# Attention tail in pairs of tiles, per-tile statistics for the last row group, FFN keys in four parts, similarities one tile ahead

## Chip, cores and metric

One Trainium2 chip, 8 cores, one launch. The metric is the device time of the slowest core, in microseconds (us). Every core runs the same program on its own copy of the inputs, rolled so that the core's own batches come first.

## What is computed

A gated cross-attention block followed by a product-key mixture of experts (PEER). Cut to what matters:

```
Q, K, V = layernorm(x) @ Wq.T, ctx @ Wk.T, ctx @ Wv.T          # 16 heads of 8
s = Q K.T / sqrt(8) + bias by position; masked where mask == 0
e = exp(s - max(s));  a = e / (1.0 + sum(e));  x = x + tanh(g0) * ((a V) @ Wo.T)
z = layernorm(x)                                               # every row of x
xn = batchnorm(z over all 8192 rows) * gamma + beta
q = xn @ w_q.T;  sim = q . keys (2 x 8 heads x 32);  top 8 of each half, top 8 of the 64 sums
o = gelu(z . key_in[idx]) * softmax(score);  out = x + tanh(g1) * sum(o * key_out[idx])
```

The statistics of the batchnorm need every row, so every core computes the attention of all 64 tiles of 128 rows (T = 64) and the second stage for its own 8 tiles only (OWN = 8).

## The kernel before, in words

Attention runs over 64 tiles, in 16 groups of four (g = k // 4, s = k % 4). Five engines each run an in-order program written out by hand: one function `step(k)` each for TensorE (L967), VectorE (L1208) and ScalarE (L738), a loop over groups for GpSimd (L562) and one for the DMA queue on SyncE (L422). Semaphores tie them together; the order of calls inside each `step` is the schedule.

For tile k: TensorE computes `scores(k)`, which begins with two matmuls that put the mask term into PSUM banks 3 and 4 (L902) and goes on with 16 for Q times K (L908). VectorE takes the maximum (L1212) and subtracts it into SBUF (`shifted_scores`, L1189, two halves). ScalarE takes the exponential (L766). One step later TensorE transposes it (`probs_T`, L918) and ScalarE copies it out (L761). Two steps later comes `values` (L930: 16 fp32 matmuls into bank 7, with a column of ones in V that yields the sum), then `attended` on VectorE (add 1, L1195; reciprocal, L1197; multiply, L1200). Three steps later `attn_turn` (L937) and `attn_out` (L722), four steps later `attn_wo` (L942, one fp32 matmul, two records), `residual` (L1205) and the row statistics of the new x (`x2_stats`, L1110). These last ones, one tile at a time, are the attention tail.

GpSimd, once for each group: mean, variance and inverse root of the row statistics (`ln_variance`, `ln_root`, L474 to L500), `normalise_z(g - 2)` and `normalise_x(g + 3)` (both L508), the low halves `q_low` (L521), `k_low` (L525), `c_low` (L529), and `mask_term(g + 1)` (L535), which turns the int32 mask into a bf16 operand. It is in-order. Its next iteration starts when `ln_variance(g + 1)` has the statistics of all tiles to 4g - 5 (L471). TensorE's `scores(4g)` waits for `mask_term(g)` (L898) and for the Q and K operands of the group (L897), which make a round trip through DRAM on the SyncE queue (`q_to_dram`, `k_to_dram`, `k_operands`, `q_operands`, L349 to L383).

After tile 63: the last residuals, `ffn_keys` (L950: 16 fp32 matmuls), the last group's root and normalisation on GpSimd and VectorE, `z_turn(15)` (L890), its statistics (L1146), the batchnorm chain (L1242 to L1251), then `normed(0)` (L799), the first similarity (L1043) and the second stage, where VectorE's top-8 instructions run back to back (L1326 to L1348), with `expert_in` (L1013) and the Gelu (L810) beside them.

Of the kernel before, what the change touches and what calls it, by code (L numbers as in the profile page):

```python
# [14 lines left out]
P = 128  # L15
# [22 lines left out]
RING = 3  # L38

# [16 lines left out]
CTX_W_SCALE = 2.0 ** 6  # L56
K_SCALE = QK_SCALE / (CTX_SCALE * CTX_W_SCALE)
# [51 lines left out]
def gated_block(nc, x, ctx_T, kpos, mask_T, g_x, g_f, wq_T, wk_T, wv_T, wo_T, gamma, beta, w_ffn, keys_T,  # L109
# [10 lines left out]
    with es:  # L120
# [10 lines left out]
        idb = sb("idb", [P, P], BF16)  # L131
# [5 lines left out]
        bn = sb("bn", [P, 8])  # L137
        z_stats = sb("z_stats", [P, NG, 6])
# [11 lines left out]
        ln_b = sb("ln_b", [P, 2 * G4])  # L150
        minus_half = sb("minus_half", [P, 1])
# [52 lines left out]
        den = carve([P, H])  # L204
        aT = carve([P, P])
# [13 lines left out]
        WvP = zcarve([P, 2, D], F16)  # L219

# [48 lines left out]
        attn_T, attn_T_sb, wo_ok, x2_ok = (sem(n) for n in ("attn_T", "attn_T_sb", "wo_ok", "x2_ok"))  # L269
# [12 lines left out]
        oh_ok = sem("oh_ok")  # L282
        fold_ps = sem("fold_ps")
# [10 lines left out]

        def of_unit(ap, gi):

            return ap[:, Q32 * gi:Q32 * gi + Q32].rearrange("p (u k) -> p u k", k=PACK)

        def wo_place(i):

            return PS[:, 7, 2 * P:3 * P] if i < T - 4 else PS[:, 4, 0:P]
# [149 lines left out]
        def _(pool):  # L451
            pool.memset(idf, 0.0).then_inc(ids, 1)
            pool.memset(idb, 0.0).then_inc(ids, 1)
            pool.memset(idh, 0.0).then_inc(ids, 1)
            pool.wait_ge(ids, 3)
            for m in (idf, idb, idh):
                pool.affine_select(out=m, in_=m, compare_op=ALU.not_equal, fill=1.0, base=0,
                                   pattern=[[-1, P]], channel_multiplier=1).then_inc(ids, 1)

            pool.memset(minus_half, -0.5).then_inc(ids, 1)  # L460
            for par in range(2):
                pool.memset(Qp[par].rearrange("p g c s t -> p (g c s t)").bitcast(F32), 0.0).then_inc(zeros, 1)
# [52 lines left out]
            def normalise_z(g):  # L515
                wait(pool, z_T, g - 1)
                normalise(znb[g % 2], g, z_stats_at(g), range(G4) if g < NG - 1 else range(2), zn_ok)
# [13 lines left out]
            def mask_term(g):  # L531
# [3 lines left out]
                pool.tensor_scalar(mb[g % 2], maskI[:, n % MASK_SLOTS, at:at + G4], 0.0, MASKED, ALU.is_equal,  # L535
                                   ALU.mult).then_inc(mask_ok, 1)

            pool.wait_ge(ids, 7)
# [23 lines left out]
            for g in range(NG + 2):  # L562
                if g >= 1:
# [3 lines left out]
                    ln_root(g + 1)  # L567
                if g >= 2:
                    normalise_z(g - 2)
                if g + 2 < NG:  # L570
                    q_low(g + 2)
                if g + 3 < NG:
                    normalise_x(g + 3, range(0, 2))
                if g + 2 < NG:
                    k_low(g + 2)
                if g + 3 < NG:
                    normalise_x(g + 3, range(2, G4))
                if g + 1 < NG:
                    mask_term(g + 1)
                if g + 3 < NG:  # L580
                    c_low(g + 3)
                number_table(g)
            pool.wait_ge(iota_ok, TABLE_PIECES + 2)
# [88 lines left out]
        def _(act):  # L672
# [41 lines left out]
            def z_out(g):  # L714
                if g < OG:
                    wait(act, z_stat, g + 1)
                    act.activation(ZT[:, GT * g:GT * g + GT], PS[:, 1, :], ACT.Copy).then_inc(z_sb, 1)

            def attn_out(i):
                wait(act, attn_T, i + 1)  # L720
                wait(act, wo_ok, i)
                act.activation(aT, PS[:, 0, 0:P], ACT.Copy).then_inc(attn_T_sb, 1)  # L722
# [15 lines left out]
            def step(k):  # L738
                g, s = divmod(k - 1, G4)
# [3 lines left out]
                elif k <= T + G4:  # L743
                    if s == 0 and g + 2 < NG:
                        q_high(g + 2)
                    if s == 1 and g + 2 < NG:
                        k_high(g + 2)
                    if s == 2 and g + 2 < NG:
                        v_out(g + 2)
                    if s == 2 and g + 3 < NG:  # L750
                        c_high(g + 3)
                    if s == 3 and g + 3 < NG:
                        x_out(g + 3)
                    if s == 3 and g >= 2:
                        z_out(g - 2)
# [12 lines left out]
                if 3 <= k < T + 3:  # L768
                    attn_out(k - 3)
# [6 lines left out]
            act.wait_ge(bn_ok, 1)  # L776
# [25 lines left out]
            normed(0, 0)  # L802

# [9 lines left out]
            def select(g, first=False, second=False, last=False):  # L813
                for k in range(G4):
                    i = G4 * g + k
                    if not (last and k == G4 - 1):
                        normed(i + 1, (k + 1) % 2)
                    wait(act, sim_ps, i + 1)
                    wait(act, idx_ok, i - 1)
                    act.activation(sim[k % 2].rearrange("p a h k -> p (a h k)"), PS[:, k % 2, :], ACT.Copy).then_inc(sim_sb, 1)  # L820
                    if first:
                        for m in range(4 * k, 4 * k + 4):
                            gelu(m)
                    if k == 1 and not first:
                        exponentials(g - 1)
                        if not second:
                            lists_out(g - 2)

            select(0, first=True)
            select(1, second=True, last=True)  # L830
# [17 lines left out]
        def _(pe):  # L848
            pe.wait_ge(ids, 6)
# [605 lines left out]
```

## Time and profile before

| | us |
|---|---|
| median of 3 runs | 444.18 (443.62 to 444.82) |
| the profiled execution | 444.02 |
| its span, first to last instruction, slowest core | 441.9 |
| spans of the 8 cores | 433.5 to 441.9 |
| busy: TensorE matmul / VectorE / ScalarE / GpSimd | 350.3 / 378.6 / 262.9 / 239.3 |

The 2.1 us between the span and the execution lie around the program. Attention takes the span to about 293 us, the seam with the batchnorm 293 to 317, the second stage the rest. In timelines a row gives start, busy time, engine, line, operation, operands and count; "[0.25 <-PE PS L908]" is idle time ahead of it and what ended it. An instruction may start while the one before it drains, so the distance from start to start, called its pitch here, is what it occupies of its engine.

### The profile page before, as it was taken

What the parts mean: (1) busy time and instruction counts of PE and PEld (TensorE: products, weight loads), DVE (VectorE), ACT (ScalarE), POOL (GpSimd) and SP (SyncE); (2) the same over time, 40 slices, a digit from 0 to 9 for tenths busy, and PEclk for the clock granted to TensorE, in tenths of its full rate; (3) what the DMA queues carried; (4) which work ended last, traced back from release to release, by engine and by line L of the source; (5) the groups of instructions that cost most, each with busy time, mean ns of one, the idle gap of its engine ahead of it and who ended that gap; (6) DMA issues with size and microseconds to landing.
All of it is one profiled execution on the core that took longest, in us unless ns stands there. A gap on an engine that the chain in (4) does not pass through costs nothing.

```text
span 441.9 us, 15057 instructions; the slowest of 8 cores (433.5 to 441.9 us)
## 1 busy us (share of the span) xinstructions
PE 350.3 (79%) x5684; PEld 287.4 (65%) x5684; DVE 378.6 (86%) x1305; ACT 262.9 (59%) x561; POOL 239.3 (54%) x495
## 2 busy tenths in 40 slices
PE   0468999999999998999999988888694131749885
PEld 0225787787887786787787877778472031639875
DVE  5448899998999999899999989973599999999972
ACT  2147888987888887888988885550474111311110
POOL 5841758887788878778778735425113654100000
PEclk9999999998899999999999999996699565657669
DMA  6546743854754764753553435400000000000000
GB/s 166 134 126 184 197 147 73 203 139 95 180 128 86 182 151 86 180 145 104 138 130 97 115 110 118 165 3 1 1 1 1 1 1 1 1 4 1 15 15 25
DMA packets 54487, 40.33 MB, mean 91 GB/s; under 512 B 7440, under 2 KB 46352, under 8 KB 54416
## 3 DMA queue, kind: packets, MB, share of 16 engines
q1 hardware_dynamic: 54416, 39.38, 35.4%
q8 instruction: 46, 0.75, 0.8%
q14 instruction: 25, 0.20, 0.2%
HBM read 29.92 MB, written 9.18 MB: 88 GB/s over the span
## 4 chain that ended last, share of the span: by engine, by line
PE 38%; DVE 30%; ACT 17%; issue 10%; POOL 2%; DMA 2%; SPq 0%; ACTq 0%; DVEq 0%; POOLq 0%
PE PS L918 8%; PE PS L930 8%; ACT AR L766 5%; DVE A L1269 5%; PE PS L942 4%; PE PS L862 4%; DVE AR L1339 4%; ACT AR L709 4%; ACT AR L761 4%; DVE AR L1189 3%; DVE AR L1212 3%; PE PS L902 2%; PE PS L870 2%; DVE AR L1326 2%; PE PS L1077 2%
## 5 line engine op out<-in xcount | busy, mean ns | idle before, releaser
L761 ACT ACTIVATE AR<-PS 128x512 f32<-128x512 f32 x128 | 69.6, 595 | 42.8 <-PE PS L918 42.3
L1212 DVE TENSOR_REDUCE AR<-PS 128x16 f32<-128x1024 f32 x64 | 77.7, 1214 | 9.8 <-PE PS L908 9.7
L1189 DVE TENSOR_TENSOR AR<-PS,AR 128x512 f32<-128x512 f32 x128 | 82.5, 686 | 2.2
L930 PE MATMUL PS<-AR 128*64 128x18 f32 x2048 | 72.3, 213 | 13.9 <-ACT AR L761 6.6
L930 PEld LDWEIGHTS PS<-AR 128*64 128x64 f32 x2048 | 66.7, 139 | 18.9 <-ACT AR L761 11.3
L766 ACT ACTIVATE AR<-AR 128x512 f32<-128x512 f32 x128 | 73.6, 631 | 0.0
L918 PE MATMUL PS<-idf,AR 128*128 128x128 f32 x512 | 68.4, 278 | 0.7 <-issue 0.7
L918 PEld LDWEIGHTS PS<-idf,AR 128*128 128x128 f32 x512 | 59.6, 144 | 1.0 <-issue 0.8
L508 POOL TENSOR_SCALAR AR<-X,ln_mean,ln_rstd 128x128 f32<-128x128 f32 x114 | 49.9, 449 | 1.7
L1269 DVE TENSOR_TENSOR A<-AR,iota 128x4096 f16<-128x4096 f16 x16 | 36.9, 2309 | 0.0
L839 ACT ACTIVATE AR<-PS 128x512 f16<-128x512 f32 x16 | 9.4, 595 | 41.0 <-PE PS L1058 41.0
L942 PE MATMUL PS<-AR 128*128 128x128 f32 x128 | 31.9, 332 | 2.2 <-DVE X L1205 0.7
L908 PEld LDWEIGHTS PS<-AR 64*128 64x128 f16 x1024 | 27.9, 113 | 6.9 <-issue 0.5
L535 POOL TENSOR_SCALAR AR<-AR 128x512 bf16<-128x512 int32 x16 | 31.2, 1953 | 1.4
L491 POOL TENSOR_TENSOR ln_pow<-ln_var,minus_half 128x8 f32<-128x8 f32 (+1 forms) x19 | 27.9, 1467 | 1.5
L908 PE MATMUL PS<-AR 64*128 64x64 f16 x1024 | 28.6, 195 | 0.0
L902 PE MATMUL PS<-idb,AR 64*128 64x512 bf16 x128 | 26.9, 398 | 1.7 <-DMA AR<-q_d 1.3
L1058 PEld LDWEIGHTS PS<-AR,A 64*128 64x128 f16 x1024 | 18.6, 114 | 14.8 <-DVE A L1269 12.4
L1058 PE MATMUL PS<-AR,A 64*128 64x16 f16 x1024 | 19.8, 176 | 10.3 <-DVE AR L1378 9.2
L1027 PE MATMUL PS<-idh,planes 128*128 128x128 f16 x80 | 8.1, 295 | 24.4 <-POOL planes L636 13.3
L870 PE MATMUL PS<-A 128*128 128x512 f16 x48 | 14.5, 416 | 15.0 <-DVE A L1161 12.0
L529 POOL TENSOR_TENSOR A<-AR,A 128x512 f16<-128x512 f32 x13 | 15.1, 1164 | 19.7 <-ACT AR L683 19.7
(132 smaller groups left out, 748.9 us busy)
## 6 DMA issues: line engine op xcount, KB each, us to landing
AR<-k_d SPq DMA_DIRECT2D x96, 64.0 KB, 3.1
AR<-q_d SPq DMA_DIRECT2D x96, 64.0 KB, 4.2
X<-in_x SPq DMA_DIRECT2D x8, 512.0 KB, 9.2
AR<-in_ctx_T SPq DMA_DIRECT2D x16, 256.0 KB, 5.6
AR<-in_mask_T SPq DMA_DIRECT2D x8, 512.0 KB, 6.8
k_d<-AR SPq DMA_DIRECT2D x16, 256.0 KB, 2.9
q_d<-AR SPq DMA_DIRECT2D x16, 256.0 KB, 3.6
AR<-kpos_d SPq DMA_DIRECT2D x16, 128.0 KB, 5.2
```

The costliest lines, as they stand in the source:

```text
L508: pool.tensor_scalar(dst[:, t, :], X[:, G4 * g + t, :], ln_mean[:, n % 2, i:i + 1], ln_rstd[:, n % 2, i:i + 1], ALU.add, ALU.mult).then_in ...
L761: act.activation(e_sb[:, 512 * n:512 * n + 512], PS[:, 5 + n, :], ACT.Copy).then_inc(e_T_sb, 1)
L766: act.activation(e[:, 512 * n:512 * n + 512], e[:, 512 * n:512 * n + 512], ACT.Exp, scale=1.0 / SCORE).then_inc(probs, 1)
L902: pe.matmul(PS[:, 3 + n, :].rearrange("p (h k) -> p h k", k=S), mb[par][r, t], idb[r, r].unsqueeze(1).broadcast_to([64, HG, S]), start=Tru ...
L908: last = pe.matmul(PS[:, 3 + n, S * h:S * h + S], Qp[par][r, h].rearrange("p c s t -> p (c s) t")[:, :, t], Kp[par][r, h, t], start=False, ...
L918: last = pe.transpose(PS[:, 5 + n, c * P:c * P + P], E[i % 2][:, 2 * p:2 * p + 2, :].rearrange("p h k -> p (h k)"), idf)
L930: last = pe.matmul(PS[64 * c:64 * c + 64, 7, 18 * p:18 * p + 18], ET[i % 2][:, p, 64 * c:64 * c + 64], Vt[g % VBUFS][:, t, c, p], start=Tr ...
L942: pe.matmul(wo_place(i), aT, WoT, start=True, stop=True).then_inc(wo_ok, 1)
L1058: last = pe.matmul(PS[:, 2 * (n % RING) + a, 2 * LO * t:2 * LO * t + 2 * LO], A[r, n % A_SLOTS, u, :, k], Bm[p % 2].rearrange("p u c l k - ...
L1189: dve.tensor_tensor(E[i % 2][:, hs, :], PS[:, 3 + n, :].rearrange("p (h k) -> p h k", k=S), rows(smax[:, hs], S), ALU.subtract).then_inc(s ...
L1212: dve.tensor_reduce(smax, PS[:, 3:5, :].rearrange("p b (h k) -> p (b h) k", k=S), AX.X, ALU.max).then_inc(max_ok, 1)
L1269: dve.tensor_tensor(A[:, n % A_SLOTS], of_unit(hi16[:, p], gi).unsqueeze(2).broadcast_to(shape), iota.unsqueeze(1).broadcast_to(shape), AL ...
```

## The change

`attended`, `attn_turn`, `attn_out`, `attn_wo` and `residual` work on pairs of tiles (pr), in alternating PSUM banks 7 and 0. The 1.0 of the denominator is put there by a matmul of an identity with a tile of ones. The transposed attention is split in two fp16 parts (`attn_low` on VectorE is new), so Wo becomes six fp16 matmuls a pair. The mask operand is 0 or 1 and the identity beside it holds -1e30. Steps change places on every engine. Core of the diff:

```diff
 # gpsimd
-                pool.tensor_scalar(mb[g % 2], maskI[...], 0.0, MASKED, ALU.is_equal, ALU.mult).then_inc(mask_ok, 1)
+                pool.tensor_scalar(mb[g % 2], maskI[...], 0.0, None, ALU.is_equal).then_inc(mask_ok, 1)
...
-            for g in range(NG + 2):
+            for g in range(NG + 1):
                 if g >= 1:
...
                     ln_variance(g + 1)
                     ln_root(g + 1)
-                normalise_z(g - 2); q_low(g + 2); normalise_x(g + 3, 0..1); k_low(g + 2); normalise_x(g + 3, 2..3)
-                mask_term(g + 1); c_low(g + 3)
+                normalise_x(g + 3); c_low(g + 3); q_low(g + 2); normalise_z(g - 2); k_low(g + 2); mask_term(g + 1)
+            pool.wait_ge(lv_ok, 1)
+            pool.tensor_tensor(last_pow, last_var, minus_half.broadcast_to([P, G4]), ALU.pow).then_inc(lp_ok, 1)
+            pool.wait_ge(lr_ok, 1)
+            wait(pool, z_T, NG - 2)
+            pool.tensor_scalar(znb[(NG - 1) % 2][:, 0, :], X[:, T - G4, :], last_mv[:, 0, 0:1], last_rstd[:, 0:1], ...)
 # scalar: q_high at s 0, z_out at s 1, k_high at s 2, x_out and v_out at s 3, c_high at s 1 behind the exponential
+                if s in (0, 2) and 4 <= k < T + 3:
+                    attn_out(k // 2 - 2)
 # tensor, step(k) behind scores(k)
+                if s == 0 and g >= 3:
+                    z_turn(g - 3)
+                if s == 0 and 4 <= k < T + 3:
+                    attn_turn(k // 2 - 2)
+                if s != 0 and 2 <= k < T + 2:
                     values(k - 2)
                 if 1 <= k < T + 1:
                     probs_T(k - 1)
+                if s == 0 and 2 <= k < T + 2:
+                    values(k - 2)
+                if s == 2 and 4 <= k < T + 3:
+                    attn_turn(k // 2 - 2)
+                if s in (1, 3) and 5 <= k:
+                    attn_wo((k - 5) // 2)
+                if k in (T, T + 1):
+                    ffn_keys(k - T)
+ # s 1: project_k(g + 2); s 2: project_v(g + 2), x_turn(g + 3); s 3: project_q(g + 3) (was s 0: project_q(g + 2))
             for k in range(T + 4):
                 step(k)
-            ffn_keys()
-            z_turn(NG - 1, 2)
+            ffn_keys(2)
+            ffn_keys(3)
+            expert_in(0)
+            z_turn(NG - 1)
 # vector
+            def attended(pr):
+                dve.wait_ge(av_ok, 2 * pr + 2)
+                dve.reciprocal(den, o[:, :, :, HD]).then_inc(den_ok, 1)
+                dve.tensor_tensor(attn, o[:, :, :, 0:HD], rows(den, HD), ALU.mult).then_inc(attn_ok, 1)
+            def attn_low(pr):
+                dve.scalar_tensor_tensor(aP[:, 1], PS[:, tail_bank(pr), 0:2 * P], ATTN_SCALE, aP[:, 0], ALU.mult, ALU.subtract)
 # step(k): reduce, attn_low (odd k), shifted_scores, residual and attended (odd k)
-                if 4 <= k:
-                    x2_stats(k - 4)
+                if s == 0 and g >= 3:
+                    z_statistics(g - 3)
+                if s in (0, 2) and 6 <= k <= T:
+                    for i in (k - 6, k - 5):
+                        x2_stats(i)
+                if s in (1, 3) and k >= T:
+                    for i in (k - 5, k - 4):
+                        last_row_stats(i)
```

`last_row_stats` runs bn_stats and bn_aggr for one of the last four tiles on VectorE, `last_variance` adds EPS, GpSimd takes the power, and `last_normalise` does three small VectorE steps and three of the four normalisations. The batchnorm chain behind the power has five links in place of six, two of them side by side. In the second stage ScalarE runs three Gelus ahead of the batchnorm's result and the rest three behind each tile, and TensorE issues similarity i + 2 once tile i has been copied out.

## Rows read from the trace of the kernel before

**Rows 1.** Windows, core 2, one group: us, busy and count by engine, clock, DMA share, GB/s.
```profile
199.54:215.66 16.12, 15.47 (x271) 12.98 (x272) 15.46 (x39) 14.21 (x32) 12.68 (x26) 1.00 0.51 137
```
**Rows 2.** Timeline of VectorE, tiles 40 and 41: start us, busy us, engine, line, operation.
```profile
198.94 0.68 DVE L1146 BATCH_NORM_STATS2 z_stats<-PS 128x6 f32<-128x512 f32 x1
199.54 1.21 DVE L1212 TENSOR_REDUCE AR<-PS 128x16 f32<-128x1024 f32 x1
200.78 1.29 DVE L1189 TENSOR_TENSOR AR<-PS,AR 128x512 f32<-128x512 f32 x2
201.99 0.34 DVE L1205 SCALAR_TENSOR_TENSOR X<-PS,gates,X 128x128 f32<-128x128 f32 x1
...
202.44 0.25 DVE L1197 RECIPROCAL AR<-AR 128x16 f32<-128x16 f32 x1
...
202.94 0.28 DVE L1110 BATCH_NORM_STATS2 ln_in<-X 128x6 f32<-128x128 f32 x1
...
203.66 1.23 DVE L1212 TENSOR_REDUCE AR<-PS 128x16 f32<-128x1024 f32 x1 [0.25 <-PE PS L908]
```
**Rows 3.** Timeline of TensorE, 202 to 215 us.
```profile
202.97 0.39 PE L902 MATMUL PS<-idb,AR 64*128 64x512 bf16 x2
...
204.59 0.49 PE L942 MATMUL PS<-AR 128*128 128x128 f32 x2
204.92 1.04 PE L918 MATMUL PS<-idf,AR 128*128 128x128 f32 x8
...
209.77 0.83 PE L879 MATMUL PS<-A 128*128 128x128 f16 x12
...
214.53 0.39 PE L902 MATMUL PS<-idb,AR 64*128 64x512 bf16 x2
```
**Rows 4.** Timeline of GpSimd, the iteration of group 10.
```profile
199.54 0.22 POOL L474 TENSOR_TENSOR ln_mean<-ln_in 128x8 f32<-128x8 f32 x1
...
204.15 1.74 POOL L508 TENSOR_SCALAR AR<-X,ln_mean,ln_rstd 128x128 f32<-128x128 f32 x4
205.86 1.16 POOL L521 TENSOR_TENSOR AR<-AR 128x512 f16<-128x512 f32 x1
...
211.07 1.95 POOL L535 TENSOR_SCALAR AR<-AR 128x512 bf16<-128x512 int32 x1
```
**Rows 5.** Groups of instructions on GpSimd, 130 to 260 us: count, busy us, mean ns.
```profile
L478 POOL TENSOR_SCALAR ln_mean<-ln_mean 128x8 f32<-128x8 f32 x7 | 1.8, 253 | 0.6
...
L480 POOL TENSOR_SCALAR ln_b<-ln_b 128x8 f32<-128x8 f32 x7 | 1.4, 197 | 0.6
```
**Rows 6.** The same view, 326 to 442 us.
```profile
L610 POOL TENSOR_SCALAR AR<-AR 128x256 f16<-128x256 uint16 x2 | 0.8, 405 | 5.7 <-DVE AR L1339 5.7
```
**Rows 7.** Timeline of VectorE: the maxima of tiles 8, 52 and 63.
```profile
66.70 1.21 DVE L1212 TENSOR_REDUCE AR<-PS 128x16 f32<-128x1024 f32 x1
...
247.67 1.21 DVE L1212 TENSOR_REDUCE AR<-PS 128x16 f32<-128x1024 f32 x1
...
290.72 1.21 DVE L1212 TENSOR_REDUCE AR<-PS 128x16 f32<-128x1024 f32 x1
```
**Rows 8.** Timeline of SyncE's DMA queue, 210 to 222 us.
```profile
210.20 0.33 SPq L357 DMA_DIRECT2D k_d<-AR  x1
...
217.60 3.83 SPq L381 DMA_DIRECT2D AR<-q_d  x6
```
**Rows 9.** Timeline of the seam, all engines.
```profile
302.42 6.87 PE L950 MATMUL PS<-A 128*128 128x32 f32 x32
...
306.56 0.60 DVE L1129 TENSOR_SCALAR AR<-X,ln_mean,ln_rstd 128x128 f32<-128x128 f32 x2 [3.19 <-POOL ln_rstd L500]
...
310.24 0.70 DVE L1146 BATCH_NORM_STATS2 z_stats<-PS 128x6 f32<-128x512 f32 x1 [3.08 <-PE PS L890]
```
**Rows 10.** Windows, core 2, the seam: columns as in rows 1.
```profile
302.00:314.00 12.00, 8.20 (x39) 7.80 (x38) 4.16 (x14) 0.96 (x2) 4.62 (x15) 0.50 0.00 0
```
**Rows 11.** Waits from 312 to 442 us: total us, times, longest.
```profile
DVE AR L1326 <- ACT AR L820: 4.0, 3, 3.4
```

More of the change, by code:

```diff
@@ L567, in _ @@
                     ln_root(g + 1)
+                if g + 3 < NG:
+                    normalise_x(g + 3, range(G4))
+                    c_low(g + 3)
+                if g + 2 < NG:
+                    q_low(g + 2)
                 if g >= 2:
@@ L811, in gelu, with sim_out @@
                                ACT.Gelu).then_inc(gel_sb, 1)
[L813 to L830, printed above, removed]
+            def sim_out(i):
+                wait(act, sim_ps, i + 1)
+                wait(act, idx_ok, i - 1)
+                act.activation(sim[i % 2].rearrange("p a h k -> p (a h k)"), PS[:, i % 2, :], ACT.Copy).then_inc(sim_sb, 1)
+            for m in range(EARLY):
+                gelu(m)
+            act.wait_ge(bn_ok, 1)
+            normed(0, 0)
+            normed(1, 1)
+            for i in range(OWN):
+                sim_out(i)
+                if i + 2 < OWN:
+                    normed(i + 2, i % 2)
+                for m in portion(i):
+                    gelu(m)
+                if i == G4 + 1:
+                    exponentials(0)
             picks_out(OG - 2)
@@ L925, in values @@
                 pe.wait_ge(v_sb, g + 1)
-                wait(pe, attn_ok, i)
-                wait(pe, x2_ok, min(i - 2, T - 4))
+                if i % 2 == 0:
+                    wait(pe, x2_ok, i // 2 - 1)
+                    pe.matmul(PS[:, tail_bank(i // 2), 0:2 * (HD + 1) * H].rearrange("p (n e) -> p n e", e=HD + 1)[:, :, HD],
+                              idh, ones, start=True, stop=False, skip_group_check=True)
+                at = (HD + 1) * H * (i % 2)
                 for p in range(HP):
@@ new lines, in attn_wo @@
+            def attn_wo(pr):
+                if pr == 0:
+                    pe.wait_ge(wkv_ok, 3)
+                pe.wait_ge(attn_lo, pr + 1)
+                for j in range(2):
+                    for of_a, of_w in PRODUCTS:
+                        last = pe.matmul(wo_place(pr)[:, P * j:P * j + P], aP[:, of_a, P * j:P * j + P], WoP[:, of_w],
+                                         start=(of_a, of_w) == PRODUCTS[0], stop=(of_a, of_w) == PRODUCTS[-1])
+                last.then_inc(wo_ok, 1)
@@ L953, in _, with ffn_keys @@
+            def ffn_keys(part):
+                if part == 0:
+                    pe.wait_ge(in_f, 32)
+                    pe.wait_ge(shifted, 2 * T)
+                for n in range(FH // 2 * part, FH // 2 * part + FH // 2):
+                    a, h = divmod(n, FH)
+                    last = pe.matmul(PS[:, 3, n * NK:n * NK + NK], wfn[:, n, :], keyT[:, a, h, :], start=True, stop=True)
+                if part == 3:
+                    last.then_inc(w2_ps, 1)
             pe.wait_ge(wkv_ok, 2)
@@ L1034, in picks_turn, with similarity @@
                 last.then_inc(picks_T, 1)
-            def sims(g):
-                for k in range(G4):
-                    i = G4 * g + k
-                    pe.wait_ge(xs_ok, i + 1)
-                    if i == 0:
-                        pe.wait_ge(w2_sb, 1)
-                    wait(pe, sim_sb, i - 1)
-                    pe.matmul(PS[:, k % 2, :], xs[k % 2], W2, start=True, stop=True).then_inc(sim_ps, 1)
-                    if g == 0:
-                        for m in range(4 * k, 4 * k + 4):
-                            expert_in(m)
+            def similarity(i):
+                pe.wait_ge(xs_ok, i + 1)
+                if i == 0:
+                    pe.wait_ge(w2_sb, 1)
+                wait(pe, sim_sb, i - 1)
+                pe.matmul(PS[:, i % 2, :], xs[i % 2], W2, start=True, stop=True).then_inc(sim_ps, 1)
             def place(n):
@@ L1078, in expert_out @@
                 last.then_inc(f_ps, 1)
-            sims(0)
-            sims(1)
+            for m in range(1, EARLY):
+                expert_in(m)
+            similarity(0)
+            similarity(1)
+            for i in range(OWN):
+                for m in portion(i):
+                    expert_in(m)
+                if i + 2 < OWN:
+                    similarity(i + 2)
             picks_turn(0)
```

251 lines of the change are left out of this document (133 added, 118 removed).

## The prediction

> **What bounds the kernel now.** I read the busy share by slice of time first: attention fills the span to about 293 us with VectorE and TensorE both at nine tenths. The window over one group of four tiles [rows 1] says the same: 16.12 us, of which TensorE 15.47, VectorE 15.46, ScalarE 14.21, GpSimd 12.68, at full clock. Then the timeline of VectorE over one tile [rows 2]. The maximum takes 1.24 us from start to start, the two subtractions 1.21, residual, add, reciprocal and multiply together 0.95, the row statistics 0.20, the z statistics 0.60; each starts 0.08 us before its predecessor's busy time ends. With x statistics (0.20) a group comes to 4 x (1.24 + 1.21 + 0.95 + 0.40) + 0.60 = 15.8 us: VectorE sets the pace and the other 0.3 is a wait for scores behind the Q projection. Last the timeline of GpSimd [rows 4], the one view that a busy share hides. Its iteration begins at 199.54, the mask operand of the next group is done at 213.02, and TensorE needs it for the scores at 214.53 [rows 3]. That path has 1.5 us to spare, on an engine that is idle a fifth of the time.
>
> **The tail in pairs.** VectorE: 128 more elements cost 0.13 us (1.21 for 1024 elements against 1.29 for two of 512, about 0.69 each, so 1.0 ns an element [rows 2]). A pair now costs 1.90. New: residual 0.39, reciprocal and multiply 0.50 + 0.09 + 0.13 = 0.72 (16 more values in the reciprocal cost between 0.02, at 1 ns each, and 0.25, all of the present time again; I take 0.09), and the added low part, priced as the residual, 0.39: 1.50. The saving is 0.40 a pair, 0.8 a group, so VectorE needs 15.0. TensorE: Wo now 0.33 a tile, 0.66 a pair; six fp16 matmuls at 0.83 / 12 make 0.41 [rows 3], the matmul of ones about 0.07, so it saves 0.2 a pair, and what it needs falls from about 15.1 to 14.8 (its busy time of 15.47 holds stretches in which it drains). ScalarE copies two tiles at once and saves 0.2 a pair. Left alone, the group would take 15.0 to 15.1.
>
> **What is moved past GpSimd.** The row statistics of tile 4g - 5 move from step 4g - 1 to step 4g, behind the subtractions and the z statistics. GpSimd's iteration waits for just these, and the mask operand, once ahead of `c_low`, is now the last thing in it. So count from the start of `scores(4g)`: 0.69 until the maximum starts where it waited for them (202.97 to 203.66 [rows 2, 3]), 1.24 and 1.21 [rows 2], 0.60 z statistics, 0.20 and 0.28 for two row statistics, 0.15 to GpSimd: 4.37. GpSimd: 4.61 to the end of the roots, four normalisations 1.71, twice, and `c_low`, `q_low` and `k_low`, one size, at 1.16 each [rows 4]: 11.51. With 0.08 for two semaphores the next group's scores start 15.96 us plus the mask operation after this group's. This closes a loop: the group cannot be shorter than 15.96 + m, against 16.12 now, whatever VectorE saves. All of GpSimd's waits for ScalarE in that list are met earlier.
>
> The mask operation m loses one of two arithmetic steps. Now it is 1.95 us for 512 values [rows 4]. Lower end: the quickest two-step form, 405 ns for 256 values [rows 6], is 0.84 ns a value over a fixed 0.2, so 0.62. Upper end: unchanged, 1.95. The row nearest in kind is the mask's own, and the one-step form at 128x8 took 253 ns where the two-step form took 197 [rows 5], so dropping a step isn't shown to help. I take 1.95 less one step at 0.42 ns a value (half of 0.84), 1.74, and the group becomes 17.70.
>
> The GPSIMD Engine Reference of the Trainium skill (section 3.1) gives about 1.8 cycles an element at 1.2 GHz for a tight single-input loop, 768 ns for 512 elements; the two-step mask at 1.95 us is far above it, and by that figure, called an estimate, a group would be 16.7 and the whole 2.7 us shorter than before.
>
> **The sum**, against the profiled execution's 444.02 us. The loop holds where the iteration has all its parts, groups 2 to 12: eleven groups, from the maximum of tile 8 to that of tile 52, now 180.97 us [rows 7]. New 11 x 17.70 = 194.7: **+13.7** (bounds +1.4 with m 0.62, +16.0 with 1.95). Before tile 8: `c_low(3)` now stands ahead of `q_low(2)`, and the operands' round trip starts later, **+1.0** (-1.0 to +2.3; below nothing because VectorE saves there too). Tiles 52 to 63: 43.05 us now [rows 7]; without x work GpSimd's loop is 14.2, VectorE's 14.1, so 15.2 (with the 1 us stall in TensorE's code that I leave in) + 14.2 + 10.6 = 40.0, and 0.1 more for the last subtraction: **-2.9**.
>
> The seam, from the last subtraction's end (293.25) to the last z statistics (310.24 [rows 9]), is 17.0. Now the keys' 16 matmuls take 6.87 at half clock [rows 9, 10] and hide GpSimd's root. New, step by step: values of tile 63 end at 5.3, reciprocal and multiply 6.05, transpose and copy 7.1, low part 7.9, Wo 8.4, residual 8.95, statistics of two tiles 9.95, variance 10.2, power 11.3, three small steps 12.0, normalised 12.85. Half of the keys is done in earlier gaps; the other half, `expert_in(0)` and the last transposes behind them end at 13.4 at full clock and 15.0 at half. I take 14.2. The batchnorm chain loses 0.4 (two links of 0.19). **-3.2** (-5.0 to -2.3). Second stage: VectorE waited 0.46 and 0.21 us for copied similarities [rows 11] (the third wait, 3.4, is the first tile's and belongs to the seam), **-0.7**; what follows is unchanged. The early Gelus cost nothing while ScalarE waits for the batchnorm.
>
> Sum: 13.7 + 1.0 - 2.9 - 3.2 - 0.7 = +7.9, so 451.9; the median of the runs stands 0.16 above the profiled execution: **452.1 us**.
>
> **Rivals.**
> - *The one-step mask is cheap* (other side). Same loop, m near 0.62: eleven groups 182.4, +1.4; sum +1.4 + 1.0 - 6.8 = -4.4, 439.8 us. It decides at m = 1.03: below that the whole is faster. For it: GpSimd has rows at a quarter of the mask's cost per value [rows 6]. Against it: [rows 5]. In between, at 1.16, the price of a two-operand instruction of this size [rows 4], +1.5, 445.7.
> - *GpSimd isn't on the path.* If its iteration starts earlier than I read, VectorE's 15.0 and the operands' trip bind. The trip is 11.2 us from the issue of the k write to the end of the last operand issue [rows 8] and about 4.5 to landing; behind the new `k_low` at 15.9 it takes 31.6 of two groups, 15.8 a group at most. At 15.1 to 15.8 the eleven groups take 166 to 174, and the whole 423 to 432. Against it: the wait at L471 and the order of the calls.
> - *The clock falls.* TensorE, with 14.8 of work in 17.7, stands idle nearly 3 us a group. If it were granted 1.2 GHz for a quarter of each group its work would be 18.5, and the whole about 461. In the seam the granted clock was 0.50 [rows 10], after a stretch of gaps. TensorE: Matmul & The Clock Gate of the Trainium skill (part 1) says that the throttled state is the default and activity lifts it; the trace agrees as far as rows 10 go.
>
> **Chances.** Forecast 0.50 (its own range 448 to 457); cheap mask 0.25 (436 to 443); in between 0.10 (443 to 448); GpSimd off the path 0.10; clock or operands worse 0.05. What a measurement of this kernel can tell from no change is about 0.3%, 1.3 us. Faster: 0.25 + 0.10 + a little of the middle = 0.36; within 0.3% 0.07; slower 0.57. The range 438 to 458 leaves out the case without GpSimd, a little of the cheap one and the clock.
>
> **What would show it.** The maxima of every fourth tile 17.7 us apart; the scores of tiles 4g waiting for L535's successor, with GpSimd's iteration starting about 4.4 us behind those scores and its mask last; that line's mean, 1.7; VectorE idle 2.7 us a group, all at one place; the z statistics of the last group about 14 us behind the last subtraction. If the maxima are under 16 us apart, the loop is refuted; if the mask takes under 1 us, only its price is.

## The result, and the profile after the change

The changed kernel takes **455.38 us** (median; 453.09 to 456.30) against 444.11 (443.62 to 444.82): a ratio of 1.0245, interval 1.0203 to 1.0287, so slower. The profiled execution took 453.09 us, 9.07 more than that of before; its span is 451.3, 9.4 more.

The head of the page of the changed kernel: span, busy time by engine, and three of the rows by slice of the span.

```profile
span 451.3 us, 14857 instructions; the slowest of 8 cores (443.0 to 451.3 us)
## 1 busy us (share of the span) xinstructions
PE 350.8 (78%) x5780; PEld 285.7 (63%) x5780; DVE 367.7 (81%) x1189; ACT 258.7 (57%) x529; POOL 229.7 (51%) x484
...
PE   0557999889898899898998989998894121658886
...
DVE  5555799788798769796797889996499999999981
...
PEclk9999999999999869998799999998698556657669
```

VectorE, at nine tenths in attention before, now alternates between 7 and 9 tenths, and TensorE between 8 and 9. The window over one group of four tiles, the counterpart of [rows 1], says it in one line (columns as there).

```profile
179.02:196.45 17.43, 15.24 (x276) 12.72 (x277) 14.64 (x30) 13.85 (x29) 12.16 (x25) 1.00 0.53 142
```

The group takes 17.43 us at full clock, where TensorE is busy for 15.24 and VectorE for 14.64 (15.46 before). VectorE did save its 0.8 us, and idles 2.8. The waits from 60 to 262 us (us in total, times, longest) show where:

```profile
POOL ln_mean L497 <- DVE ln_in L1161: 45.2, 11, 5.2
ACT AR L785 <- PE PS L942: 36.5, 25, 3.9
DVE AR L1287 <- PE PS L932: 28.5, 27, 2.1
PEld PS L926 <- issue: 26.1, 24, 2.8
```

Read them as a ring: GpSimd waits 4 to 5 us once a group for the row statistics, TensorE's weight load up to 2.8 us ahead of the scores' first matmul (L926; "issue" means that the row shows no releaser, but the mask was done 0.1 us before), VectorE and ScalarE for TensorE. The timelines of TensorE, VectorE and GpSimd over one turn of the ring (start, duration, engine, line; what ended the idle time in brackets):

```profile
191.38 0.39 PE L926 MATMUL PS<-masked,AR 64*128 64x512 bf16 x2 [2.03 <-issue]
192.09 1.22 DVE L1287 TENSOR_REDUCE AR<-PS 128x16 f32<-128x1024 f32 x1 [2.14 <-PE PS L932]
193.34 1.29 DVE L1257 TENSOR_TENSOR AR<-PS,AR 128x512 f32<-128x512 f32 x2
194.55 0.69 DVE L1212 BATCH_NORM_STATS2 z_stats<-PS 128x6 f32<-128x512 f32 x1
195.15 0.47 DVE L1161 BATCH_NORM_STATS2 ln_in<-X 128x6 f32<-128x128 f32 x2
195.77 0.21 POOL L497 TENSOR_TENSOR ln_mean<-ln_in 128x8 f32<-128x8 f32 x1 [4.49 <-DVE ln_in L1161]
...
207.20 1.52 POOL L558 TENSOR_SCALAR AR<-AR 128x512 bf16<-128x512 int32 x1
...
208.82 0.39 PE L926 MATMUL PS<-masked,AR 64*128 64x512 bf16 x2 [2.02 <-issue]
```

Scores to scores is 17.44 us. GpSimd starts 4.39 behind the first scores (4.37 in the prediction), its list is 11.43 (11.51), the mask 1.52, and 0.1 goes to semaphores.

Where the 9.4 us of span are, from the maxima of tiles 8, 52 and 63, now at 68.37, 263.94 and 303.13 (66.70, 247.67 and 290.72 in [rows 7]):

| stretch | before | after | difference | predicted |
|---|---|---|---|---|
| to tile 8 | 66.70 | 68.37 | +1.7 | +1.0 |
| groups 2 to 12 | 180.97 | 195.57 | +14.6 | +13.7 |
| tile 52 to the last subtraction's end | 45.58 | 41.94 | -3.6 | -2.9 |
| from there to the first maximum of similarities | 23.73 | 21.75 | -2.0 | -3.2 |
| from there to the end | 124.9 | 123.7 | -1.2 | -0.7 |

The last two rows are single stretches of some microseconds, so I also took them on all eight cores of each profiled execution, from the timelines. Medians, before and after: last subtraction to the last z statistics 16.07 and 15.88; from there to the first maximum 6.75 and 5.73; from there to the end 125.0 and 123.9. By these the seam gained 1.2, not 2.0: the profiled core of before, at 16.99, was one of the slower four there. The medians of the first three rows are 66.2 and 66.0 (-0.2), 178.4 and 193.1 (+14.7), 44.4 and 42.0 (-2.5), so the +1.7 of the first row belongs to the profiled core too.

The eleven groups hide an offset. At 17.43 to 17.45 they would be 191.8. One was 16.90, and two were 19.63 and 19.58. Around the second of these, the windows of that core show what TensorE did ahead of the slow stretch:

```profile
203.00:206.50 3.50, 3.50 (x66) 2.83 (x62) 2.99 (x6) 3.44 (x10) 3.50 (x7) 1.00 0.32 112
206.50:209.00 2.50, 0.48 (x3) 0.15 (x4) 0.85 (x3) 2.12 (x5) 2.22 (x2) 1.00 0.40 113
209.00:219.20 10.20, 10.20 (x130) 9.20 (x127) 6.33 (x11) 3.81 (x8) 5.23 (x16) 0.56 0.38 108
```

TensorE was busy for 0.48 of 2.5 us at full clock, and then had a granted clock of 0.56 on average, most of the 10.2 us at the lower of its two levels (1.2 GHz). Eight transposes (L942) took 1.76 us there, against 1.09 at 196.36, a group earlier. The idle stretch itself is the gap ahead of L926 that nearly every group has. On the eight cores the clock fell 18 times between 66 and 262 us, 16 of them within 1.5 us of the end of such a gap of 2.0 us; most of the gaps passed without a fall.

### The profile page after: what moved, and what is told of

Same layout as the page of the kernel before. It is cut to its first block, busy times and chain, and to the rows that moved or that the text cites. A ratio compares the mean times of both kernels' runs of the same rounds, so it can differ in the third digit from the quotient of the medians.

```text
span 451.3 us, 14857 instructions; the slowest of 8 cores (443.0 to 451.3 us)
## 1 busy us (share of the span) xinstructions
PE 350.8 (78%) x5780; PEld 285.7 (63%) x5780; DVE 367.7 (81%) x1189; ACT 258.7 (57%) x529; POOL 229.7 (51%) x484
## 4 chain that ended last, share of the span: by engine, by line
PE 41%; DVE 31%; issue 12%; POOL 8%; DMA 4%; ACT 2%; SPq 1%; DVEq 0%; POOLq 0%; ACTq 0%
PE PS L957 9%; PE PS L942 8%; DVE A L1355 5%; DVE AR L1425 5%; PE PS L886 4%; PE PS L926 4%; DVE AR L1287 3%; PE PS L932 3%; DVE AR L1257 3%; DVE AR L1412 3%; POOL ln_pow L514 2%; PE PS L1121 2%; PE PS L881 2%; POOL AR L531 2%; DVE AR L1381 2%
## 5 line engine op out<-in xcount | busy, mean ns | idle before, releaser
L957 PE MATMUL PS<-AR 128*64 128x18 f32 x2048 | 74.4, 216 | 0.0
L942 PE MATMUL PS<-idf,AR 128*128 128x128 f32 x512 | 73.0, 288 | 0.7 <-issue 0.7
L957 PEld LDWEIGHTS PS<-AR 128*64 128x64 f32 x2048 | 68.0, 143 | 4.4 <-issue 0.5
L942 PEld LDWEIGHTS PS<-idf,AR 128*128 128x128 f32 x512 | 58.7, 146 | 2.4 <-issue 0.9
L926 PE MATMUL PS<-masked,AR 64*128 64x512 bf16 x128 | 29.5, 400 | 23.6 <-issue 16.5
L497 POOL TENSOR_TENSOR ln_mean<-ln_in 128x8 f32<-128x8 f32 (+1 forms) x18 | 3.9, 218 | 76.0 <-DVE ln_in L1161 68.0
L926 PEld LDWEIGHTS PS<-masked,AR 64*128 64x128 bf16 x128 | 7.4, 93 | 50.0 <-issue 39.1
L932 PEld LDWEIGHTS PS<-AR 64*128 64x128 f16 x1024 | 29.2, 114 | 7.2 <-issue 2.2
L932 PE MATMUL PS<-AR 64*128 64x64 f16 x1024 | 30.5, 197 | 0.7 <-issue 0.7
L1075 PE MATMUL PS<-idh,planes 128*128 128x128 f16 x80 | 8.4, 301 | 26.8 <-POOL planes L661 16.6
L1102 PEld LDWEIGHTS PS<-AR,A 64*128 64x128 f16 x1024 | 18.6, 114 | 16.7 <-DVE A L1355 14.9
L1102 PE MATMUL PS<-AR,A 64*128 64x16 f16 x1024 | 19.8, 176 | 11.9 <-DVE AR L1464 10.2
L514 POOL TENSOR_TENSOR ln_pow<-ln_var,minus_half 128x8 f32<-128x8 f32 (+1 forms) x18 | 26.9, 1496 | 1.4
L894 PE MATMUL PS<-A 128*128 128x512 f16 x48 | 15.6, 441 | 14.9 <-DVE A L1227 11.9
L552 POOL TENSOR_TENSOR A<-AR,A 128x512 f16<-128x512 f32 x13 | 15.2, 1166 | 22.4 <-ACT AR L708 22.4
```

The costliest lines, as they stand in the source:

```text
L514: pool.tensor_tensor(y, var, minus_half.broadcast_to(list(var.shape)), ALU.pow).then_inc(ln_step, 1)
L926: pe.matmul(PS[:, 3 + n, :].rearrange("p (h k) -> p h k", k=S), mb[par][r, t], masked[r, r].unsqueeze(1).broadcast_to([64, HG, S]), start= ...
L932: last = pe.matmul(PS[:, 3 + n, S * h:S * h + S], Qp[par][r, h].rearrange("p c s t -> p (c s) t")[:, :, t], Kp[par][r, h, t], start=False, ...
L942: last = pe.transpose(PS[:, 5 + n, c * P:c * P + P], E[i % 2][:, 2 * p:2 * p + 2, :].rearrange("p h k -> p (h k)"), idf)
L957: last = pe.matmul(PS[64 * c:64 * c + 64, tail_bank(i // 2), at + 18 * p:at + 18 * p + 18], ET[i % 2][:, p, 64 * c:64 * c + 64], Vt[g % VB ...
L1102: last = pe.matmul(PS[:, 2 * (n % RING) + a, 2 * LO * t:2 * LO * t + 2 * LO], A[r, n % A_SLOTS, u, :, k], Bm[p % 2].rearrange("p u c l k - ...
```

## Experiments

All times are medians; "groups" are groups 2 to 12 on all eight cores of the profiled execution (88 of them), from maximum to maximum: the changed kernel has a median of 17.39 and 9 of 88 over 18.5 us, the kernel before 16.11 and 1. "Half clock" is what the granted clock lacked from 66 to 262 us, counted as time at 0.5 and averaged over the eight cores: 14.9 us in the changed kernel, 3.1 before. In the changed kernel and all its variants that is the time at 0.5; in the kernel before, 2.3 of the 3.1 come from one stretch of 24.8 us at a granted 0.81 on each of cores 2 and 3.

The kernel before took 443.97 us beside runs 1, 2, 5 and 9, 444.44 beside 3, 4, 7 and 10, and 446.27 beside 6, 8, 11 and 12; ratios are to it. The changed kernel did not run again beside them. Runs 4, 9, 10, 11 and 12, which leave its groups at 17.39, took 457.2 to 461.8 us against its 455.38. So differences of a few us between totals of variants show nothing, and the readings below rest on stretches of the traces.

**1. A dearer mask.** `mask_term` with two steps again:

```diff
-... maskI[...], 0.0, None, ALU.is_equal)
+... maskI[...], 0.0, 1.0, ALU.is_equal, ALU.mult)
```

> The changed kernel with the mask operation in two arithmetic steps again (is_equal, then times 1.0), nothing else. Loop theory: the operation takes 1.95 in place of 1.52 us and every group from 2 to 12 is 0.43 longer, 17.86; the whole 11 x 0.43 = 4.7 us more, 460. Rival, GpSimd off the path (it is idle over 4 us a group): no change, 455. Rival, the order of TensorE's steps: no change, 455.

467.64 us, ratio 1.0525 (1.0477 to 1.0574). The mask operation's row in GpSimd's groups by form, 130 to 260 us, changed kernel and then this one:

```profile
L558 POOL TENSOR_SCALAR AR<-AR 128x512 bf16<-128x512 int32 x7 | 10.7, 1522 | 0.0
```

```profile
L558 POOL TENSOR_SCALAR AR<-AR 128x512 bf16<-128x512 int32 x7 | 13.7, 1962 | 0.0
```

0.44 us more in the instruction, 0.47 more in the median group (17.86): it is on the path to the full. The total rose by more than the 5 us of the loop, and came 7.6 above the 460 expected; half clock rose to 26.1 us a core, 20 groups being over 18.5. What the rest of the rise is made of was not told apart.

**2. The mask third in GpSimd's order.**

```diff
                     normalise_x(g + 3, range(G4))
+                if g + 1 < NG:
+                    mask_term(g + 1)
+                if g + 3 < NG:
                     c_low(g + 3)
...
-                if g + 1 < NG:
-                    mask_term(g + 1)
                 number_table(g)
```

> The changed kernel with one call moved: the mask operand of the next group stands behind the four x normalisations on GpSimd and no longer last. Loop theory (statistics, GpSimd's iteration, mask, next scores close a loop of 15.9 us plus the mask): the mask is done 4.37 + 4.61 + 1.71 + 1.52 = 12.2 us behind the scores of tile 4g, so it binds nothing; next in line are normalise_z and the operands' trip, 15.5 to 15.8 us a group in place of 17.43. Time 455.4 - 11 x 1.8 - some 3 us of stretches at half clock = 430 to 438, VectorE's waits for scores in attention under 15 us. Rival, the order of TensorE's own steps is what costs: the work of each engine and its order are as they were, so 455 and groups of 17.4. Rival, the granted clock: the dips to 0.5 stay, and with them at least 4 us of the loss.

458.81 us, ratio 1.0297 (1.0237 to 1.0356): a miss in the total, where 430 to 438 was expected. On the slowest core groups of 15.31 alternate with ones of 17.0 to 24.3; over the cores the median is 15.92, with 30 of 88 over 18.5. So the loop did open, and something else closed every second group. SyncE's queue and the wait that it ends:

```profile
122.66 1.80 SPq L365 DMA_DIRECT2D AR<-in_mask_T  x1
124.51 0.43 SPq L360 DMA_DIRECT2D X<-in_x  x1
124.98 0.58 SPq L369 DMA_DIRECT2D AR<-in_ctx_T  x1
...
134.18 0.63 ACT L708 ACTIVATE A<-AR 128x512 f16<-128x512 f32 x1 [5.71 <-DMA AR<-in_ctx_T]
```

The context load is issued behind the mask and X loads, which stand there in every second group, and is used 9.2 us later.

**3. The same with the context load one group earlier**, ahead of the mask and X loads, and **4. that load alone** in the changed kernel, as a control.

```diff
+            load_ctx(3)
             for g in range(NG):
-                if g + 3 < NG:
-                    load_ctx(g + 3)
...
                     q_to_dram(g + 2)
+                if g + 4 < NG:
+                    load_ctx(g + 4)
+                if g + 2 < NG:
                     k_to_dram(g + 2)
```

> The mask third in GpSimd's order, as in the run before, and each group's ctx load one group earlier on SP's queue, ahead of the mask and X loads. Theory (the loop of k_low, operand trip, scores, mask was undone, and the stalls of every second group came from a ctx load that lands behind the mask and X loads while c_high now wants it two steps sooner): every group 15.3 to 15.8, no ScalarE wait on in_ctx_T over 1 us, total 430 to 438. Rival A (the stall is ScalarE's or the DMA rings' own load, the q and k trips being late too): alternate groups stay at 17 to 24 and the total at 450 to 459. Rival B (clock: with TensorE idle a third of the time, stretches of it run at a granted clock of 0.5 whatever the order): groups 15.3 with single ones of 17 to 20, total 438 to 446.

> The changed kernel with only the ctx loads one group earlier on SP's queue; the control for the run above. Theory: ctx is no part of the loop that sets 17.4 us a group (1.3 us of waits on it in all), so groups stay 17.4 and the total 453 to 457. Rival (the ctx load sets the c_high place in this order too): groups under 17.0, total under 450.

The first took 452.33 us, 1.0156 (1.0073 to 1.024), far over its 430 to 438; the control 460.55, 1.0318 (1.0197 to 1.044), with groups of 17.39 as expected, 12 over 18.5 and a half clock of 18.6 us. So the context load is no part of the changed kernel's loop. With the mask third the wait for it is gone from the list, but the stall has moved (waits, 60 to 262 us):

```profile
POOL ln_mean L499 <- DVE ln_in L1164: 49.7, 12, 7.3
...
PEld PS L929 <- DMA AR<-q_d: 24.4, 9, 5.9
...
ACT AR L715 <- DMA q_d<-AR: 18.3, 10, 4.7
```

The median group is 16.6, with 15 of 88 over 18.5. My theory of the stall was half right: the operands' round trip through memory is late as well. Why it lands so late in this order I did not settle.

**5. The row statistics earlier**, at the end of the odd steps.

```diff
+                if s in (1, 3) and 5 <= k < T:
+                    for i in (k - 5, k - 4):
+                        x2_stats(i)
                 if s == 0 and g >= 3:
                     z_statistics(g - 3)
...
-                if s in (0, 2) and 6 <= k <= T:
-                    for i in (k - 6, k - 5):
-                        x2_stats(i)
```

> The changed kernel with the row statistics of a pair taken at the end of the odd step in which its residual is added, so before and not behind the next step's maximum and subtractions; GpSimd's order is as changed, mask last. Loop theory: GpSimd's iteration starts about 2.7 us earlier against the scores, the loop is 15.96 + 1.52 - 2.7 = 14.8 us, under VectorE's 15.0, and the group takes 15.0 to 15.4: 425 to 433, faster than before the change. Rival, only the mask's own place matters: no change, 455. Rival, TensorE's order: 455.

445.08 us, ratio 0.99 (0.9853 to 0.9946), where 425 to 433 was expected. Median group 15.69, above the expected 15.0 to 15.4; the spans of the cores run from 426.1 to 443.3 us, and the slowest has single groups of up to 17.4 and takes 47.0 us from tile 52 to the last subtraction (43.9 to 48.6 on the others). GpSimd's wait for the statistics falls from 45.2 to 6.9 us, and the next one shows:

```profile
POOL A L552 <- ACT AR L708: 29.9, 12, 5.4
...
PEld PS L926 <- DMA AR<-q_d: 11.8, 7, 2.9
...
POOL ln_mean L497 <- DVE ln_in L1161: 6.9, 9, 2.0
```

GpSimd now reaches `c_low` (L552) before ScalarE's high part exists, and holds `q_low` and `k_low` behind it.

**6. `c_low` last, nothing else.**

```diff
                     normalise_x(g + 3, range(G4))
-                    c_low(g + 3)
...
                     mask_term(g + 1)
+                if g + 3 < NG:
+                    c_low(g + 3)
```

> The changed kernel with c_low behind the mask operand in GpSimd's iteration, nothing else. Theory (group length = the sum of the loop's links, 15.96 + 1.52 us, and c_low is one of them): one c_low of 1.16 us leaves the loop, groups 16.3, total 455.4 - 11 x 1.16 = 442.6, so 439 to 446. Rival A (c_low, now last, comes late for the context products of step 4g + 1, which are on the path too): groups 17.0 to 17.5, total 451 to 457. Rival B (what helped in the run with both edits was the early statistics alone): no change, groups 17.4.

443.26 us (439.34 to 451.28), beside 446.27 for the kernel before; there is no interval, so this is no shown gain over before. Against the changed kernel the profiled executions say 439.34 and 453.09, and the eleven groups 178.4 us and 193.1 (medians of the cores). The window of a group, slowest core:

```profile
198.80:215.06 16.26, 15.25 (x277) 12.74 (x277) 14.65 (x29) 13.81 (x30) 12.14 (x25) 1.00 0.37 103
```

16.26 is 17.43 less the 1.16 of `c_low` (1.17), the median group being 16.26 too, and half clock is down to 0.4 us a core. Same work, one instruction moved.

**7 and 8. Both edits**: with the context loads ahead, and without these but with the last z transposes ahead of the first expert products.

> x statistics at the end of the odd steps, GpSimd's order x, q_low, z, k_low, mask, c_low, and ctx one group earlier. Theory: with the statistics two steps sooner and c_low behind the mask, neither the DVE statistics nor c_high holds k_low, so the loop is shorter than the busiest engines' 15.0 to 15.5 us a group: groups 15.0 to 15.6, total 422 to 432, faster than the kernel before. Rival A (c_low, now last, is late for the next group's context products, and the wait moves there): groups 16 to 17, total 437 to 447. Rival B (half clock stretches whatever the order): groups 15.3 with some of 17 to 20, total 433 to 443.

> x statistics at the end of the odd steps, c_low behind the mask, the last z transposes ahead of the first expert products; ctx loads where the changed kernel has them. Theory (ctx has no part in it, and groups are bound by the engines' own 15.2 us): groups 15.2 to 15.5 on most cores, total 433 to 438, a ratio of 0.975 to 0.987. Rival (ctx loads behind mask and X become late once the order is faster, as in the run with the mask third): alternate groups of 16 to 19, total 440 to 448.

The first took 437.35 us, 0.9859 (0.9774 to 0.9944), 5 us over its range; the second **432.69 us, 0.9675 (0.9617 to 0.9733)**, faster than both kernels. Median groups 15.22 and 15.21. In the second the window reads:

```profile
194.40:209.60 15.20, 15.18 (x277) 12.65 (x277) 14.67 (x31) 13.82 (x30) 12.15 (x24) 1.00 0.51 144
```

TensorE is busy for 15.18 of 15.20, so it sets the pace at last. Both have 3 of 88 groups over 18.5; what is left on the slowest cores is single waits of 4 to 8 us, for operands from memory and for ScalarE's high part of k. The second came out under the 433 to 438 expected.

**9. The last z transposes ahead of the first expert products**, alone.

```diff
-            expert_in(0)
             z_turn(NG - 1)
+            expert_in(0)
```

> The changed kernel with the first expert_in behind the last transposes of the seam, not ahead of them. In the profile the last group was normalised at 319.4 and its transposes start at 320.4, behind four records of expert_in at half clock that end at about 320.8. If TensorE's queue is what holds the last z statistics, the transposes start 1 us earlier, the whole is 0.7 to 1.2 us shorter (454.4) and the first Gelu later by as much, which nothing waits for. If GpSimd's normalisation or the slow transposes themselves hold it, no change.

458.55 us, ratio 1.0359 (1.0312 to 1.0405), with unchanged groups; the total can't show a microsecond. The seam can. By the median of the cores the last subtraction is now 14.78 us ahead of the last z statistics instead of 15.88, but these are 6.92 ahead of the first maximum instead of 5.73: 21.7 in all, against 21.6. What was won was given back: the early Gelus stand ahead of the normed x in ScalarE's order, and now came late. This kernel's last z statistics, third Gelu and first maximum:

```profile
325.23 0.70 DVE L1212 BATCH_NORM_STATS2 z_stats<-PS 128x6 f32<-128x512 f32 x1 [1.35 <-PE PS L914]
...
329.25 0.60 ACT L833 ACTIVATE AR<-PS 128x512 f32<-128x512 f32 x1 [0.27 <-PE PS L1058]
...
332.13 1.59 DVE L1412 MAX8 AR<-AR 128x8 f32<-128x32 f32 x16 [3.60 <-ACT AR L840]
```

and the changed kernel, with the first expert products ahead of the transposes:

```profile
318.95 2.05 PE L1058 MATMUL PS<-ZT,kinT 128*128 128x256 f32 x4
...
320.80 1.06 PE L914 MATMUL PS<-idf,AR 128*128 128x128 f32 x4
...
321.90 0.70 DVE L1212 BATCH_NORM_STATS2 z_stats<-PS 128x6 f32<-128x512 f32 x1 [2.50 <-PE PS L914]
...
327.63 1.59 DVE L1412 MAX8 AR<-AR 128x8 f32<-128x32 f32 x16 [2.43 <-ACT AR L840]
```

In the first the batchnorm chain ends at about 328.5, and the Gelu at 329.85.

**10. The keys whole.** The calls of `ffn_keys(k - T)` out of the steps, and all four parts behind the loop.

> The changed kernel with the keys' four parts all behind the loop, as before the change. Theory (two parts of some 3.46 us at half clock, or 1.8 at full, fill idle time of TensorE in the last steps, and the end is on its queue): last subtraction to the last group's z statistics 16.0 + 1.7 to 3.5, thus 17.7 to 19.5 us; groups stay 17.4; total 456 to 460. Rival (the tail's wait is DVE's and ScalarE's, the keys are covered anyway): 15.5 to 16.5 us and the same total within 1.

461.75 us (458.38 to 463.60). Last subtraction to the last z statistics 18.5 us (median of the cores; 15.88 in the changed kernel), within what was expected: the two parts in the gaps are worth 2.6 us. The rest of the total is the loop's: 15 groups over 18.5 here, half clock 20.7 us.

**11. One similarity in flight.**

```diff
             similarity(0)
-            similarity(1)
...
-                if i + 2 < OWN:
-                    similarity(i + 2)
+                if i + 1 < OWN:
+                    similarity(i + 1)
```

with `normed(i + 1)` ahead of `sim_out(i)` on ScalarE.

> The changed kernel with one similarity in flight instead of two (similarity(i + 1) behind tile i's expert products; one x normalised ahead). Theory (this part of the change is worth the 0.7 us of VectorE's waits that I put on it, 1.25 measured for the whole second stage): from VectorE's first maximum of similarities to the end 124.4 to 125.0 us against 123.7, total up by 0.7 to 1.3, which is under what the runs' spread shows. Rival (it pays much more, since the similarity would stand behind expert products at half clock): second stage 126 us or longer.

459.33 us, 1.0281 (1.0201 to 1.0362). The slowest core's second stage took 124.4 us from its first maximum (332.70) to the end (457.1), as expected, but over the cores the median is 124.26 against 123.91: 0.3 us, under the 0.7 to 1.3 that I had put on it. And these 0.3 are not a wait for similarities: behind the first tile VectorE waits 0.21 us for copied ones on every core of either kernel. They stand in its wait for the last products (L1464 in the changed kernel), 5.12 against 4.83 by the medians. From the last z statistics to the first maximum the median is 5.73 in both.

**12. TensorE's gap filled.** Fourteen transposes of a constant into a bank that the scores overwrite, ahead of the wait for the mask operand:

```diff
+                if t == 0 and 2 <= g < NG - 1:
+                    wait(pe, shifted, 2 * (i - 1) + 1)
+                    for x in range(14):
+                        pe.transpose(PS[:, 3, P * (x % 4):P * (x % 4) + P], idf, idf)
```

> The changed kernel with 14 more transposes of a constant (their result is overwritten) on TensorE in groups 2 to 14, just where it waits 2.8 us a group for the mask operand; 1.9 us at full clock. Theory (the stretches at a granted clock of 0.5, which cost 2.2 us in 9 of 88 groups over the eight cores, follow from TensorE's idling): almost no group over 18.5 us left (0 to 2 of 88), groups 17.4, total 450 to 453. Rival A (the clock falls by load or of itself, not by idling): as many or more stretches at 0.5, groups of 19.6 as often or longer, total 455 to 462. Rival B (the transposes are not covered and delay the scores): every group 17.6 to 19.3.

457.21 us (454.70 to 466.68), 1.0238 (1.0157 to 1.0319). Groups stay at 17.39, so the extra work is covered, and half clock falls from 14.9 to 2.1 us a core: idling did bring the clock down. But the total did not follow. Six of 88 groups are still over 18.5. Four hold a stretch at half clock, the other two (19.26 and 18.71) are at full clock, with TensorE waiting 2 to 3 us for "issue" in the middle of the group (L978), as in this list of waits for 160 to 182 us on the slowest core:

```profile
PEld PS L978 <- issue: 2.8, 1, 2.8
PE PS L978 <- issue: 2.6, 1, 2.6
```

So what half clock costs the total stays open. By the rows it is 2.2 us for a 10.2 us stretch in a group, and the 9 groups over 18.5 on the eight cores of the changed kernel all hold a stretch of 6.8 or 10.2 us. In run 12 three of the four cores without half clock took 190.8 us for the eleven groups, which in the changed kernel took 190.9 to 196.2; but the mean of the eight is 193.1 against 193.5, as other stalls stood in its place.

## Why the prediction was right, and where it missed

**The loop was right.** The prediction said that a group can't be shorter than 15.96 us plus the mask operation. Measured: 15.96 + 1.52 = 17.48 against 17.43, the 0.05 being mostly GpSimd's list, 11.43 and not 11.51. Run 1 lengthened one link by 0.44 and the group by 0.47; run 6 took out a link of 1.16 and the group lost 1.13 to 1.17. The rival in which GpSimd isn't on the path is refuted by that, though its price for a group without the loop, 15.1 to 15.8, is what runs 5, 7 and 8 reached by opening it.

**The price of the mask was mis-sized.** 1.74 predicted, 1.52 measured, so 17.70 a group should have been 17.48: 2.4 us too much over eleven groups. The step that failed is the price of a dropped arithmetic step, taken as 0.42 ns a value; run 1 shows 0.44 us for 512 values, 0.86 ns each. That is near the 0.84 which the prediction had found for a whole two-step instruction and then halved. The estimate from the Trainium skill (GPSIMD Engine Reference, section 3.1), 768 ns for 512 elements as a best case, would have had a group of 16.7; the measured 1.52 us is twice it, and the measurement decides. So the cheap mask, the rival on the other side, fell: it needed m under 1.03.

**The clock, a rival at one chance in twenty, came in part.** Two half clock stretches on the profiled core cost 4.4 us beside the 17.43 of each other group, which more than covered the 2.4 above. With a first group of 16.90 the sum reads +14.6 against +13.7, closer than its terms, which is luck: an overpriced mask stood in for a clock that the sum had at nothing. Run 12 shows that the idling brought the clock down. The rival (461 us) had a quarter of each group at 1.2 GHz, and it was 14.9 of 196 us. A stretch of 10.2 us is 5.1 us of work at full clock too little, by an estimate from its length, and the group grew by 2.2; it had idled 2.2 (17.43 less 15.24) before. TensorE: Matmul & The Clock Gate of the Trainium skill (part 1) has the throttled state as default and activity lifting it; the windows at 206.5 and 209.0 agree, TensorE being busy for 0.48 of 2.5 us ahead of the fall to 0.56.

**Before tile 8** +1.7 against +1.0, within the bounds, but -0.2 by the medians of the cores, so the +1.0 isn't borne out. **Tiles 52 to 63 with the last subtraction** -3.6 against -2.9, and -2.5 by the medians; no run tells this apart.

**The seam was overrated.** 14.2 us were predicted from the last subtraction to the last z statistics, and 16.0 came (15.88 by the median of the cores), beyond the step's own upper end of 15.0; by the medians this part gained 0.2 us and not 2.8. The normalisation ended at 13.5 (12.85 predicted), and the last transposes started 1.4 behind it, since the first expert products stood ahead of them, and these behind 3.46 us of keys at half clock. The step that failed is the end of TensorE's queue there. Moving the transposes ahead (run 9) wins 1.1 us at the statistics and nothing at the maximum. Two links of 0.19 were also to go from the batchnorm chain, but from the last z statistics' start to ScalarE's first use of its end it takes 3.34 us, and took 3.40: what VectorE's links save behind the power, the step to them from GpSimd's power (0.77 us from start to start, 0.58 before) takes back. What did go is 1.0 us of VectorE's wait for the first copied similarity: 3.4 in [rows 11], 2.43 now. The prediction has no such term; it is the clock. The windows over the first similarity, before and after:

```profile
314.10:316.30 2.20, 2.11 (x3) 1.08 (x4) 0.00 (x0) 0.42 (x3) 0.00 (x0) 0.50 0.04 7
```

```profile
325.70:327.00 1.30, 1.22 (x3) 0.68 (x4) 0.00 (x0) 0.47 (x3) 0.00 (x0) 1.00 0.00 0
```

On all eight cores of the kernel before it ran at a granted 0.50 and took 2.79 us from its start to the first maximum; on all eight of the changed kernel it ran at 1.00 and took 1.85. Ahead of it TensorE had been busy for 0.20 of 4 us (310 to 314) before, and now had run the first expert products. That the keys' parts in the gaps pay is shown by run 10, 2.6 us.

**The second stage** gave 1.1 to 1.2 us instead of 0.7. By the medians of the cores VectorE's waits for copied similarities fell from 0.68 to 0.21, where the prediction had them fall to nothing, and its wait for TensorE ahead of the last products, which the prediction left unchanged, from 5.37 to 4.83; in the waits of the profiled cores from the first maximum to the end this row is, before and after:

```profile
DVE AR L1378 <- PE PS L1068: 5.3, 1, 5.3
```

```profile
DVE AR L1464 <- PE PS L1112: 4.6, 1, 4.6
```

The similarity ahead isn't what brings the first of these (run 11 has 0.21 without it); what does is open, as is what shortens the second.

The range of 438 to 458 held the time. The prediction's total was 3.3 us low against the median of the runs, and 1.2 against the profiled execution (451.9 against 453.1). So close a total is in part luck, as the clock and the seam, short by 4.4 and 1.2 us, met a mask and a second stage with errors the other way.

## What to carry to other kernels

When an engine with idle time is part of a ring of waits (here VectorE, GpSimd, TensorE and back), add up the links of the ring against the period: the order of its instructions counts, not its busy share, and whatever no one in the ring waits for belongs behind the last link. The change saved VectorE 0.8 us a group and still made the group 1.3 us longer, because the statistics moved one step later and the mask went to the end. With the statistics back in the odd steps, `c_low` behind the mask and the last z transposes first, the same change takes 3.3% less than the kernel before (run 8). After each link that is opened, look for the next: it was ScalarE's high part in run 5, a context load and the operands' trip in runs 2 and 3.

## What was not expected of the hardware

- On GpSimd a compare of 128x512 int32 into bf16 took 1.52 us with one arithmetic step and 1.96 with a second one: 0.44 us for the second.
- TensorE's granted clock fell to its lower level for stretches of 3.4 to 10.2 us inside a loop in which it was busy for 15.24 of 17.43 us: 14.9 us a core with 2.2 us of idle time a group, nearly all in one gap, 2.1 with the gap filled, 0.4 in run 6, whose TensorE idles 1.0 of 16.26 us.
- With TensorE busy on expert products ahead of it, the first similarity ran at full clock on all eight cores, 1.85 us to the first maximum, and at half clock, 2.79 us, on all eight where TensorE had idled.
- A context load issued behind a mask load and an X load was used only 9.2 us after its issue, and ScalarE waited 5.7 us for it.
